# An early-fusion block on one core: half B's tokens in a bank of their own, loads in halves, last pooling scores from the sequence, and another order of calls in every queue

## The chip, the cores and the metric

One core of a Trainium2 chip runs the whole program in one launch. The metric is device time in microseconds. TensorE (PE) multiplies, VectorE (DVE), ScalarE (ACT) and GpSimd (POOL) work elementwise, SyncE (SP) issues most transfers. Each engine executes its own list of instructions in order; semaphores are the only ties between the lists.

## The reference

Eight sequences of 177 positions with 128 features: 49 image tokens and 128 text tokens. All is float32.

```python
# tokens: patches (8, 49, 768) of 16x16 pixels in three channels
x = patches @ W_patch + b_patch + pos_embed
coords, spinor = x @ W_coord + b_coord, x @ W_spinor + b_spinor
x = (coords @ W_embed + b_embed) * sum(spinor**2) + x
tokens = layernorm(x) @ W_out + b_out
h = concat([tokens, txt], axis=1)
# attention: linear, 8 heads of 16, with decay lam ** (i - j), causal
q, k, v = split(layernorm(h) @ W_qkv + b_qkv)
q, k = (elu(q) + 1) / 4, elu(k) + 1
out = (q_d . cumsum(k_d v)) / (q_d . cumsum(k_d) + 1e-6)
h = h + layernorm(out @ W_out + b_out)
# feed-forward: two experts of eight for each sequence
xn = layernorm(h)
pooled = sum(softmax(xn @ attn_w + attn_b, over positions) * xn)
g = two largest of softmax(pooled @ gate_w + gate_b), normalised
h = h + sum_e g_e * gelu(gelu(xn @ w1_e + b1_e) @ w2_e + b2_e)
```

## The kernel before

Everything is held feature-major: 128 features on the partitions, 8 x 177 = 1416 positions on the columns. The host only lays arrays out. The result of a product goes to PSUM, 8 banks of 512 float32 columns.

*Tokens.* The image tokens are worked in two halves, A (sequences 0 to 3) and B (4 to 7), of 196 columns. `embed(a)` sums six products over the 768 pixels; `coordinates`, `manifolds`, `tok_center`, `tok_variance` and `tok_project` are one or two products each, with VectorE (`add_positions`, `coordinates`, `enhance`, `tok_normalize`, `tokens_out`) and ScalarE (`spinor_square`, `manifold_bias`, `tok_square`, `tok_rstds`) between them. Half A uses banks 0 and 1, half B banks 2 and 3 (`tok_bank`, line 256).

*First layer norm and projections.* Four sets: text A and B (512 columns), image A and B (196). For each: `center_set`, `square_of_set`, `variance_set`, `log_of_set`, `rstd_of_set`, `normalize_set`, then `project_q` and `project_k`, exponent and relu of both on ScalarE (`q_parts`, `k_parts`), `elu_q`, `elu_k`, `pair_queries` and `decay_keys`. The banks stand in `SET_BANKS` (line 214).

*Attention.* One sequence at a time: `scores(b)` makes the masked score products of eight heads into banks 0 to 3 (16 matmuls, small ones on 32 rows), `mask(b)` on VectorE takes banks 0 and 1, `copy_late(b)` on ScalarE banks 2 and 3, which GpSimd masks afterwards (`mask_copies`); `values(b)` and `attend(b)` give the numerator. `scores(0)` waits for `tok_in_h` = 2 (line 1216), that is until VectorE has written the tokens of half B (line 780). The denominator comes from `running_sums` (VectorE), `multiply_sums` (GpSimd), `denominators` (one product for a group) and `den_reciprocal`; `divide(b)` joins them.

*Groups.* From the output projection on, two sequences make a group of 354 columns. `project_out`, `square_out`, `variance_out`, `rstd_out` and `residual` give h1; `center_h1`, `square_h1`, `variance_h1`, `rstd_h1`, `normalize_h1` give xn3. Pooling: `pool_scores(g)` multiplies xn3 by the pooling weights, `score_shifts` takes the maximum, `exp_pool` the exponent, `pool_group` the weighted sum, `gates` and `gate_logits` the logits, `gate_top` (nine small VectorE instructions, lines 926 to 962) the two experts, `spread_gates` brings gates and indices to all partitions, `keep_gates` stores them. For groups 1 to 3 the exponent of the gates is GpSimd's (`late_exponent`).

*Experts.* 16 units (sequence and expert). GpSimd's `fetch(u)` copies an expert's weights out of a resident array by the chosen index; `up(u)` and `down(u)` are eight matmuls each (a half unit), with `gelu_hidden` and `gelu_out` on ScalarE, and `combine` and `combine_last` on VectorE, which SP stores.

The order of the work is nothing but the order in which these small functions are called at the end of each engine's block: lines 424 to 472 for GpSimd, 553 to 700 for ScalarE, 823 to 846 and 982 to 1080 for VectorE, 1155 to 1176 and 1316 to 1447 for TensorE. `keep_warm` issues products of ones on TensorE: 10 pairs before the patches arrive and 2 after `project_out(last)`. The loads are issued at lines 364 to 370 (SP) and 476 to 478 (ACT).

## Time and profile before

| | us |
|---|---|
| median of 3 runs | 122.31 (121.77 to 124.64) |
| the profiled execution | 122.28 |
| its span, first to last instruction | 120.5 |
| TensorE busy in the span | 105.8 |

The profile is of one execution on the core; all times in it count from the start of its span. "PE" rows are matmuls, "PEld" the loading of their stationary operand, which overlaps. A row of the timeline gives start, length, engine, line, operation, output<-inputs, count, and in brackets the idle time ahead of it and what ended it. All matmuls are issued from line 1085, so they are told apart by their tiles. The ends of matmuls are modelled; the distance from one start to the next is the better measure of a product in a dense stretch.

### The profile page before, as it was taken

What the parts mean: (1) busy time and instruction counts of PE and PEld (TensorE: products, weight loads), DVE (VectorE), ACT (ScalarE), POOL (GpSimd) and SP (SyncE); (2) the same over time, 40 slices, a digit from 0 to 9 for tenths busy, and PEclk for the clock granted to TensorE, in tenths of its full rate; (3) what the DMA queues carried; (4) which work ended last, traced back from release to release, by engine and by line L of the source; (5) the groups of instructions that cost most, each with busy time, mean ns of one, the idle gap of its engine ahead of it and who ended that gap; (6) DMA issues with size and microseconds to landing.
All of it is one profiled execution on the core that took longest, in us unless ns stands there. A gap on an engine that the chain in (4) does not pass through costs nothing.

```text
span 120.5 us, 2472 instructions
## 1 busy us (share of the span) xinstructions
PE 105.8 (88%) x842; PEld 82.7 (69%) x842; DVE 67.3 (56%) x209; ACT 76.4 (63%) x185; POOL 44.4 (37%) x58
## 2 busy tenths in 40 slices
PE   5986899786999989996998979995899999999990
PEld 5964575543657756564665538594799999999980
DVE  5012566977588998677645885939555151112121
ACT  2102488954897537656764559966995677667730
POOL 2001207003936766261404059467451995000000
PEclk9999999999999999999999999999999999999999
DMA  3995999500000000000000000000010010010000
GB/s 72 381 406 184 306 393 459 240 0 0 5 5 0 5 0 0 5 0 0 0 5 0 0 0 8 3 0 0 0 30 0 30 36 0 30 33 0 30 30 30
DMA packets 3083, 8.22 MB, mean 68 GB/s; under 512 B 256, under 2 KB 2304, under 8 KB 2944
## 3 DMA queue, kind: packets, MB, share of 16 engines
q1 hardware_dynamic: 1872, 6.96, 15.0%
q10 hardware_dynamic: 1200, 1.13, 3.0%
q8 instruction: 6, 0.10, 0.4%
q14 instruction: 5, 0.04, 0.1%
HBM read 7.36 MB, written 0.72 MB: 67 GB/s over the span
## 4 chain that ended last, share of the span: by engine, by line
PE 58%; ACT 18%; DVE 10%; DMA 5%; POOL 4%; issue 3%; DVEq 0%
PE ps L1085 58%; DMA patch_in<-patches 5%; ACT hid_slots L632 2%; DVE q_pair L801 2%; DVE pool_prod L910 2%; POOL s_all L418 1%; ACT sq L599 1%; POOL s_all L420 1%; ACT sq L607 1%; ACT L678 1%; DVE score_bias L902 1%; DVE k_seq L808 1%; POOL k_dec L395 1%; ACT q_seq L504 1%; ACT den_log L585 1%
## 5 line engine op out<-in xcount | busy, mean ns | idle before, releaser
L455 POOL COPY w_slots<-expert_w 128x1029 f32 x8 | 8.5, 1094 | 9.5 <-issue 5.6
L418 POOL TENSOR_SCALAR_AFFINE_SELECT s_all<-s_all 128x256 f32<-128x256 f32 x16 | 7.0, 458 | 12.2 <-ACT s_all L580 12.2
L1085 PE MATMUL ps<-hid_slots,w_slots 128*128 128x177 f32 x64 | 11.2, 314 | 0.0
L1085 PE MATMUL ps<-sq,prm 128*128 128x354 f32 (+2 forms) x24 | 9.9, 495 | 1.4 <-ACT sq L607 0.7
L632 ACT ACTIVATE hid_slots<-ps,w_slots 128x177 f32<-128x177 f32 x32 | 10.4, 418 | 1.0 <-PE ps L1085 1.0
L1085 PE MATMUL ps<-k_sum,w_slots 128*128 128x177 f32 x64 | 10.9, 316 | 0.0
L1085 PEld LDWEIGHTS ps<-hid_slots,w_slots 128*128 128x128 f32 x64 | 10.0, 190 | 0.7 <-ACT hid_slots L632 0.5
L1085 PE MATMUL ps<-q_pair,k_dec 32*128 32x98 f32 (+1 forms) x128 | 8.6, 380 | 1.8 <-ACT sq L599 1.2
L580 ACT ACTIVATE s_all<-ps 128x904 f32<-128x904 f32 x8 | 7.4, 921 | 4.1 <-PE ps L1085 4.1
L1085 PEld LDWEIGHTS ps<-k_sum,w_slots 128*128 128x128 f32 x64 | 9.8, 190 | 0.1
L1049 DVE SCALAR_TENSOR_TENSOR rden<-eo_slots,gate_all,acc_sb 128x177 f32<-128x177 f32 x8 | 3.9, 485 | 10.6 <-ACT eo_slots L693 10.6
L409 POOL TENSOR_SCALAR h_beta<-h,prm 128x708 f32<-128x708 f32 x2 | 4.2, 2100 | 14.2 <-DVE h L780 14.2
L1085 PEld LDWEIGHTS ps<-q_pair,k_dec 32*128 32x128 f32 x128 | 5.9, 183 | 5.0 <-issue 3.2
L1042 DVE SCALAR_TENSOR_TENSOR acc_sb<-eo_slots,gate_all,q_seq 128x177 f32<-128x177 f32 x8 | 3.6, 446 | 9.8 <-ACT eo_slots L693 9.8
L1085 PEld LDWEIGHTS ps<-s_all,v_all 128*32 128x32 f32 x256 | 6.3, 109 | 3.7 <-issue 2.8
L868 DVE TENSOR_TENSOR s_all<-ps,mask_all 128x904 f32<-128x904 f32 x8 | 8.7, 1085 | 0.0
L1085 PE MATMUL ps<-s_all,v_all 128*32 128x49 f32 (+1 forms) x256 | 7.9, 262 | 0.8 <-POOL s_all L420 0.8
L1085 PEld LDWEIGHTS ps<-sq,prm 128*128 128x128 f32 x24 | 3.8, 188 | 4.6 <-ACT sq L607 2.2
L1085 PE MATMUL ps<-ones 128*128 128x177 f32 x24 | 5.8, 412 | 1.2 <-DVE ones L706 1.2
L1085 PEld LDWEIGHTS ps<-ones 128*128 128x128 f32 x24 | 5.5, 266 | 1.5 <-DVE ones L706 1.2
L1085 PE MATMUL ps<-xn,prm 128*128 128x512 f32 (+1 forms) x16 | 5.9, 480 | 0.3 <-DVE xn L785 0.3
L445 POOL TENSOR_TENSOR gl<-euler,gl 2x8 f32<-2x8 f32 x3 | 4.9, 1641 | 2.4 <-DVE gl L967 2.3
(142 smaller groups left out, 243.6 us busy)
## 6 DMA issues: line engine op xcount, KB each, us to landing
expert_w<-experts SPq DMA_DIRECT2D x1, 4116.0 KB, 12.4
out<-rden SPq DMA_DIRECT2D x8, 88.5 KB, 1.7
prm<-params SPq DMA_DIRECT2D x1, 645.0 KB, 9.1
patch_in<-patches ACTq DMA_DIRECT2D x1, 588.0 KB, 5.7
patch_in<-patches SPq DMA_DIRECT2D x1, 588.0 KB, 7.7
h<-text ACTq DMA_DIRECT2D x2, 256.0 KB, 10.1
patch_w<-w_patch SPq DMA_DIRECT2D x1, 384.0 KB, 5.5
prm<-params SPq DMA_DIRECT2D x1, 351.5 KB, 6.1
```

The lines of the kernel that those rows point to most:

```text
L409: nc.gpsimd.tensor_scalar(h_beta[:, half], h[:, half], P("attn_beta"), None, ALU.add)\
L418: nc.gpsimd.affine_select(low[:, j], low[:, j], [[0, 2], [1, LO]], ALU.is_ge, 0.0, base=0, channel_multiplier=-1).then_inc(late_masked, 1)
L445: nc.gpsimd.tensor_tensor(gl[:, g, 2, :], euler[:], gl[:, g, 4, :], ALU.pow).then_inc(gate_exp_ready, 1)
L455: nc.gpsimd.tensor_copy(w_fix[u % 8], expert_w[:, bass.ds(e, 1), :].rearrange("p a n -> p (a n)"))\
L580: nc.scalar.activation(s_all[b % 2][:, 2:4, :], score_banks(1), ACT.Identity).then_inc(copied, 1)
L632: nc.scalar.activation(hid[u % 3][:, c, :], hid_place(u, c), ACT.Gelu, bias=w_fix[u % 8][:, B1_AT + c:B1_AT + c + 1]).then_inc(hid_ready, 1)
L801: dve.tensor_tensor(pairs[:, :, half * BATCH // 2:(half + 1) * BATCH // 2, at:at + n], set_view(q_seq, s).unsqueeze(1).to_broadcast(shape) ...
L868: dve.tensor_tensor(s_all[b % 2][:, 0:2, :], score_banks(0), mask_all[:].unsqueeze(1).to_broadcast([128, 2, PAIR_COLS]), ALU.mult).then_in ...
L910: dve.scalar_tensor_tensor(out=pool_prod[:, b % 2, :], in0=bcols(xn3, b), scalar=1.0, in1=bcols(pool_exp, b), op0=ALU.mult, op1=ALU.mult, ...
L1042: dve.scalar_tensor_tensor(out=acc, in0=eo[0], scalar=gate_all[:, u:u + 1], in1=bcols(h1, b), op0=ALU.mult, op1=ALU.add).then_inc(acc_read ...
L1049: dve.scalar_tensor_tensor(out=bcols(out_sb, b), in0=eo[1], scalar=gate_all[:, u:u + 1], in1=acc, op0=ALU.mult, op1=ALU.add).then_inc(acc_ ...
L1085: return nc.tensor.matmul(*args, **kw)
```

## The change

- Loads: the patch weights and the patches of each half go in two transfers of three chunks; `embed` waits for each half of both. The parameters go in three transfers instead of two, reordered; the mean table, the table that sums the spinor and the positions are no longer loaded but written on VectorE at the start (two memsets, one of four rows, one scan). 7 warm-up pairs instead of 10.
- Banks: half B's tokens and image set B's norm and projections use the two halves of bank 6 (`POST_X`); text set B uses banks 7 and 5. `scores(0)` no longer waits for half B's tokens; `attend(0)` waits for the log of text set B.
- Last group: `last_pool_scores` multiplies h1 of group 3 by the centred pooling weights (made once, `pooling_weights`), `scale_last_scores` multiplies by the reciprocal root afterwards; this replaces `pool_scores(3)`. The variance of that group has bank 2.
- GpSimd: `add_beta(1)` moves behind `mask_copies(4)`, `fetch(2)` ahead of `late_exponent(1)`; fetches 5 and 6 wait for the last score shifts and the last pooled sums; `fetch(7)` goes behind the late exponents.
- The calls of all queues are reordered up to the eighth unit; `keep_warm(2, 2)` is gone. From there TensorE runs `down(u - 1)` behind `up(u)` instead of `down(u - 2)`.

```diff
-WARM_UPS = 10
+WARM_UPS = 7
...
-SPREAD_BANKS = (3, POST_Y, AV, AV)
+SPREAD_BANKS = (3, POST_Y, 3, 3)
...
+    return 2 if g == GROUPS - 1 else post_x(g)
...
-SET_BANKS = ((4, 5, 5, 4), (6, 7, 7, 6), (1, 0, 0, 1), (AV, AV, POST_Y, POST_X))
+SET_BANKS = ((4, 5, 5, 4), (POST_Y, AV, POST_Y, POST_Y), (1, 0, 0, 1))
...
-    if s == IMG_B and which < 2:
-        return bank(AV, SET_COLS[s], at=which * SET_COLS[s])
+    if s == IMG_B:
+        return tok_bank(1, which % 2)
...
+def tok_bank(a, which, rows=slice(0, 128)):
+
+    if a == 0:
+        return bank(which, TOK_HALF, rows)
+    return bank(POST_X, TOK_HALF, rows, at=which * TOK_HALF)
...
-    sp.dma_start(patch_w[:], w_patch).then_inc(patch_w_loaded, 16)
+    sp.dma_start(patch_w[:, 0:SPLIT, :], w_patch[:, 0:SPLIT, :]).then_inc(patch_w_loaded[0], 16)
     sp.dma_start(prm[:, 0:EARLY_COLS], params[:, 0:EARLY_COLS]).then_inc(early_params_loaded, 16)
-    sp.dma_start(patch_in[:, 1, :, :], patches[:, 1, :, :]).then_inc(patches_loaded[1], 16)
-    sp.dma_start(prm[:, EARLY_COLS:PARAM_COLS], params[:, EARLY_COLS:PARAM_COLS]).then_inc(params_loaded, 16)
+    sp.dma_start(patch_w[:, SPLIT:PATCH_CHUNKS, :], w_patch[:, SPLIT:PATCH_CHUNKS, :])\
+        .then_inc(patch_w_loaded[1], 16)
+    sp.dma_start(prm[:, EARLY_COLS:MID_COLS], params[:, EARLY_COLS:MID_COLS]).then_inc(mid_params_loaded, 16)
+    for c in range(2):
+        part = slice(c * SPLIT, (c + 1) * SPLIT)
+        sp.dma_start(patch_in[:, 1, part, :], patches[:, 1, part, :]).then_inc(patches_loaded[1][c], 16)
+    sp.dma_start(prm[:, MID_COLS:LOADED_COLS], params[:, MID_COLS:LOADED_COLS]).then_inc(params_loaded, 16)
...
     add_beta(0)
-    add_beta(1)
     multiply_sums(0)
     mask_copies(0)
     multiply_sums(1)
     mask_copies(1)
+    mask_copies(2)
     decay_keys(TEXT_B)
-    mask_copies(2)
     mask_copies(3)
     multiply_sums(2)
     mask_copies(4)
+    add_beta(1)
+    multiply_sums(3)
     mask_copies(5)
-    multiply_sums(3)
     mask_copies(6)
     mask_copies(7)
...
     pool.wait_ge(experts_loaded, 16)
     pool.wait_ge(gates_ready, 2)
     fetch(0)
     fetch(1)
+    fetch(2)
     late_exponent(1)
-    fetch(2)
     fetch(3)
     pool.wait_ge(gates_ready, 4)
-    for u in range(4, 8):
-        fetch(u)
+    fetch(4)
+    pool.wait_ge(score_bias_ready, GROUPS)
+    fetch(5)
+    pool.wait_ge(pooled_ready, GROUPS)
+    fetch(6)
     late_exponent(2)
     late_exponent(3)
+    fetch(7)
     pool.wait_ge(gates_ready, 2 * GROUPS)
     for u in range(8, UNITS):
         fetch(u)
...
+    last = GROUPS - 1
+    spinor_square(0)
+    manifold_bias(0)
+    decays()
+    square_of_set(TEXT_A)
+    tok_square(0)
+    log_of_set(TEXT_A)
+    tok_rstds(0)
+    rstd_of_set(TEXT_A)
+    q_exponent(TEXT_A)
+    square_of_set(IMG_A)
+    q_positive(TEXT_A)
+    log_of_set(IMG_A)
+    rstd_of_set(IMG_A)
+    spinor_square(1)
+    k_parts(TEXT_A)
+    q_parts(IMG_A)
+    k_parts(IMG_A)
+    square_of_set(TEXT_B)
+    manifold_bias(1)
     copy_late(0)
+    tok_square(1)
+    log_of_set(TEXT_B)
+    tok_rstds(1)
+    rstd_of_set(TEXT_B)
+    den_reciprocal(0)
+    copy_late(1)
     square_of_set(IMG_B)
     q_parts(TEXT_B)
     log_of_set(IMG_B)
     rstd_of_set(IMG_B)
+    copy_late(2)
     k_parts(TEXT_B)
+    den_reciprocal(1)
     q_parts(IMG_B)
     k_parts(IMG_B)
     copy_late(3)
     square_out(0)
     rstd_out(0)
     copy_late(4)
+    square_h1(0)
     den_reciprocal(2)
     rstd_h1(0)
+    square_out(1)
     copy_late(5)
+    rstd_out(1)
     exp_pool(0)
     den_reciprocal(3)
     square_h1(1)
+    copy_late(6)
     rstd_h1(1)
     copy_late(7)
     square_out(2)
+    exp_gate(0)
+    rstd_out(2)
     exp_pool(1)
     square_out(last)
+    square_h1(last - 1)
     rstd_out(last)
     rstd_h1(last - 1)
     nc.scalar.preload_act_table(ACT.Gelu)
     gelu_hidden(0)
+    square_h1(last)
     gelu_hidden(1)
     nc.scalar.preload_act_table_set("natural_log_exp_and_others")
     rstd_h1(last)
...
+    def pooling_weights():
+        dve.wait_ge(pool_wc_done, 1)
+        dve.tensor_tensor(pool_wc128[:], ones[:, 0:128],
+                          bank(VALUE, 1, at=SPREAD_AT).to_broadcast([128, 128]), ALU.mult)\
+            .then_inc(pool_wc_ready, 1)
+    def scale_last_scores():
+        g = GROUPS - 1
+        dve.wait_ge(last_score_done, 1)
+        dve.wait_ge(h1_rstd_ready, GROUPS)
+        dve.tensor_tensor(gcols(pool_exp, g), bank(VALUE), rstd2[:, g % 2, :], ALU.mult)\
+            .then_inc(last_score_ready, 1)
...
+    add_positions(0)
+    coordinates(0)
+    enhance(0)
+    projection_weights()
+    pair_masks()
+    tok_normalize(0)
+    normalize_set(TEXT_A)
+    decay_tables()
+    tokens_out(0)
+    add_positions(1)
+    coordinates(1)
+    elu_q(TEXT_A)
+    normalize_set(IMG_A)
+    pair_queries(TEXT_A)
+    elu_k(TEXT_A)
+    elu_q(IMG_A)
+    elu_k(IMG_A)
+    decay_keys(TEXT_A)
+    decay_keys(IMG_A)
+    pair_queries(IMG_A)
+    dve.wait_ge(v_zeroed, 3)
+    projection_bias()
+    add_value_bias(0)
+    enhance(1)
+    running_sums(0)
+    running_sums(1)
+    mask(0)
+    add_value_bias(1)
+    tok_normalize(1)
+    normalize_set(TEXT_B)
+    running_sums(2)
+    running_sums(3)
+    tokens_out(1)
+    mask(1)
+    add_value_bias(2)
+    elu_q(TEXT_B)
+    divide(0)
+    pair_queries(TEXT_B)
+    normalize_set(IMG_B)
+    mask(2)
+    divide(1)
+    elu_k(TEXT_B)
+    elu_q(IMG_B)
+    mask(3)
+    add_value_bias(3)
+    divide(2)
+    elu_k(IMG_B)
+    pair_queries(IMG_B)
+    running_sums(4)
+    running_sums(5)
+    decay_keys(IMG_B)
+    residual(0)
+    add_value_bias(4)
+    mask(4)
+    running_sums(6)
+    divide(3)
+    running_sums(7)
+    normalize_h1(0)
+    add_value_bias(5)
+    mask(5)
+    score_shifts(0)
+    divide(4)
+    add_value_bias(6)
+    residual(1)
+    pool_group(0)
+    mask(6)
+    divide(5)
+    add_value_bias(7)
+    normalize_h1(1)
+    mask(7)
+    gate_logits(0)
+    pooling_weights()
+    divide(6)
+    score_shifts(1)
+    gate_top(0)
+    divide(7)
+    residual(2)
+    keep_gates(0)
+    pool_group(1)
     residual(last)
     gate_logits(1)
+    normalize_h1(last - 1)
     shift_gates(1)
+    score_shifts(last - 1)
     sum_gates(1)
     gate_top(1)
     keep_gates(1)
+    scale_last_scores()
     normalize_h1(last)
     score_shifts(last)
     pool_group(last - 1)
     pool_group(last)
     gate_logits(last - 1)
+    shift_gates(last - 1)
+    combine(0)
     gate_logits(last)
     shift_gates(last)
+    combine_last(0)
+    combine(1)
+    combine_last(1)
     sum_gates(last - 1)
     sum_gates(last)
     gate_top(last - 1, last)
     keep_gates(last - 1)
     keep_gates(last)
     for b in range(2, BATCH):
         combine(b)
         combine_last(b)
...
+    def last_pool_scores():
+        pe.wait_ge(h1_ready, GROUPS)
+        pe.wait_ge(pool_wc_ready, 1)
+        mm(bank(VALUE), pool_wc128[:], gcols(h1, GROUPS - 1), start=True, stop=True)\
+            .then_inc(last_score_done, 1)
...
-        if u == 7:
+        if u == 3:
+            pe.wait_ge(h1_log, GROUPS)
+        if u == 9:
...
+    embed(0, 0, PATCH_CHUNKS)
+    pe.wait_ge(early_params_loaded, 16)
+    pe.wait_ge(tables_ready, 3)
+    coordinates(0)
+    manifolds(0)
+    center_set(TEXT_A)
+    tok_center(0)
+    variance_set(TEXT_A)
+    tok_variance(0)
+    embed(1, 0, PATCH_CHUNKS)
+    pe.wait_ge(mid_params_loaded, 16)
+    tok_project(0)
+    project_q(TEXT_A)
+    center_set(IMG_A)
+    coordinates(1)
+    variance_set(IMG_A)
+    project_k(TEXT_A)
+    project_q(IMG_A)
+    project_k(IMG_A)
+    center_set(TEXT_B)
+    manifolds(1)
+    values(0)
+    scores(0)
+    variance_set(TEXT_B)
+    tok_center(1)
+    values(1)
+    tok_variance(1)
+    scores(1)
+    denominators(0)
+    attend(0)
+    tok_project(1)
+    project_q(TEXT_B)
+    center_set(IMG_B)
+    values(2)
+    variance_set(IMG_B)
+    scores(2)
+    project_k(TEXT_B)
+    denominators(1)
+    attend(1)
+    project_q(IMG_B)
+    project_k(IMG_B)
+    scores(3)
+    values(3)
+    project_out(0)
+    attend(2)
+    variance_out(0)
+    attend(3)
+    values(4)
+    scores(4)
+    center_h1(0)
+    denominators(2)
+    variance_h1(0)
+    values(5)
+    attend(4)
+    scores(5)
+    project_out(1)
+    pool_scores(0)
+    variance_out(1)
+    values(6)
+    scores(6)
+    denominators(3)
+    center_h1(1)
+    attend(5)
+    values(7)
+    variance_h1(1)
+    scores(7)
+    attend(6)
+    gates(0)
+    project_out(2)
+    pool_scores(1)
+    variance_out(2)
+    attend(7)
     project_out(last)
     spread_gates(0)
+    center_h1(last - 1)
     variance_out(last)
     variance_h1(last - 1)
+    up(0)
     gates(1)
+    center_h1(last)
+    pool_scores(last - 1)
     pe.wait_ge(gate_logits_ready, 2)
     up(1)
+    last_pool_scores()
+    variance_h1(last)
+    pe.wait_ge(h1_normed, GROUPS - 1)
     down(0)
     spread_gates(1)
     up(2)
+    down(1)
     up(3)
+    up(4)
     gates(last - 1)
     gates(last)
+    up(5)
     down(2)
     down(3)
     up(6)
+    down(4)
+    down(5)
     spread_gates(last - 1)
     spread_gates(last)
     for u in range(7, UNITS):
         up(u)
+        down(u - 1)
     down(UNITS - 1)
```

## Rows read from the trace of the kernel before

**Rows 1.** The page: busy time of the engines, and the chain that ended last by engine.
```profile
PE 105.8 (88%) x842; PEld 82.7 (69%) x842; DVE 67.3 (56%) x209; ACT 76.4 (63%) x185; POOL 44.4 (37%) x58
...
PE 58%; ACT 18%; DVE 10%; DMA 5%; POOL 4%; issue 3%; DVEq 0%
```

**Rows 2.** Windows: stretch, length, busy time of each engine, granted clock, DMA share, GB/s.
```profile
29.00:85.00 56.00, 50.49 (x536) 34.32 (x536) 42.09 (x118) 38.01 (x81) 28.80 (x39) 1.00 0.01 2
...
81.10:85.00 3.90, 2.02 (x16) 1.64 (x14) 3.68 (x14) 2.47 (x6) 2.52 (x3) 1.00 0.00 0
85.00:117.40 32.40, 32.35 (x214) 31.82 (x214) 10.06 (x49) 23.39 (x72) 11.55 (x10) 1.00 0.07 20
```

**Rows 3.** Waits of TensorE: engine, line, releaser, us in total, times, longest.
```profile
PE ps L1085 <- DVE pooled L915: 1.9, 2, 1.3
```

**Rows 4.** Timeline, 6 to 21 us.
```profile
6.63 2.23 PE L1085 MATMUL ps<-patch_in,patch_w 128*128 128x196 f32 x12 [0.35 <-DMA patch_in<-patches]
...
16.80 0.45 ACT L525 ACTIVATE decay_q<-prm,lam 128x177 f32<-128x177 f32 x1
...
17.49 0.42 DVE L780 TENSOR_SCALAR h<-ps,prm 128x196 f32<-128x196 f32 x1 [0.15 <-PE ps L1085]
...
19.57 1.00 DVE L741 TENSOR_SCALAR decay_pair<-decay_q,pair_mask 128x177 f32<-128x177 f32 x2
```

**Rows 5.** Windows of the first transfers, columns as in rows 2.
```profile
0.00:3.80 3.80, 2.57 (x9) 2.57 (x10) 1.65 (x7) 1.28 (x1) 0.66 (x5) 1.00 0.44 128
3.80:5.00 1.20, 1.20 (x6) 1.20 (x5) 0.00 (x0) 0.00 (x0) 0.00 (x0) 1.00 1.03 418
5.00:5.50 0.50, 0.50 (x5) 0.50 (x4) 0.00 (x0) 0.00 (x0) 0.00 (x0) 1.00 0.95 356
```

**Rows 6.** Timeline, 21 to 30 us: VectorE, and the first scores.
```profile
21.38 0.36 DVE L785 TENSOR_TENSOR xn<-ps,rstd 128x196 f32<-128x196 f32 x1 [0.21 <-ACT rstd L495]
...
23.39 0.35 DVE L764 TENSOR_TENSOR patch_in<-patch_in,ps 128x196 f32<-128x196 f32 x1
...
25.99 0.36 DVE L813 TENSOR_TENSOR k_dec<-k_seq,decay_k 128x196 f32<-128x196 f32 x1
...
29.07 1.07 PE L1085 MATMUL ps<-q_pair,k_dec 32*128 32x354 f32 x16 [0.61 <-DVE h L780]
```

**Rows 7.** Timeline of TensorE, 43 to 59 us, dense stretches.
```profile
43.91 0.71 PE L1085 MATMUL ps<-prm,xn 128*128 128x128 f32 x4
44.45 0.76 PE L1085 MATMUL ps<-sq,prm 128*128 128x354 f32 x2
...
56.17 1.07 PE L1085 MATMUL ps<-q_pair,k_dec 32*128 32x354 f32 x16 [1.19 <-ACT sq L599]
57.18 0.98 PE L1085 MATMUL ps<-s_all,v_all 128*32 128x177 f32 x32
58.09 0.86 PE L1085 MATMUL ps<-qk_sum,prm 128*128 128x354 f32 x2
58.79 0.76 PE L1085 MATMUL ps<-q_seq,prm 128*128 128x354 f32 x2
```

**Rows 8.** Timeline of VectorE: first and last of the gate selection of group 0.
```profile
66.60 0.14 DVE L932 RECIPROCAL gl<-gl 2x1 f32<-2x1 f32 x1
...
67.91 0.23 DVE L959 TENSOR_TENSOR gate_rows<-prm,gate_cat 2x4 f32<-2x4 f32 x2
```

**Rows 9.** Timeline, 74 to 84 us.
```profile
74.64 2.02 POOL L455 COPY w_slots<-expert_w 128x1029 f32 x2
...
75.15 1.53 DVE L935 TENSOR_TENSOR gl<-gl 2x8 f32<-2x8 f32 x1
...
83.41 1.28 ACT L686 ACT_TABLE_LOAD   x1
```

**Rows 10.** Loads of ones, 1.2 to 4.2 us and all: count, ns min/median/max, starts, forms.
```profile
L1085 PEld LDWEIGHTS ps<-ones x11: 288/337/338, 1.2 to 4.0; 128*128 128x128 f32 x11
...
L1085 PEld LDWEIGHTS ps<-ones x24: 187/303/338, 1.2 to 67.7; 128*128 128x128 f32 x24
```

More of the change, by code:

```diff
@@ L254, in set_decay @@
             return part.unsqueeze(1).to_broadcast([128, BATCH // 2, part.shape[1]])
-        def tok_bank(a, which):
-            return bank(2 * a + which, TOK_HALF)
-        patch_w_loaded = sem("patch_w_loaded")
+        def tok_bank(a, which, rows=slice(0, 128)):
+            if a == 0:
+                return bank(which, TOK_HALF, rows)
+            return bank(POST_X, TOK_HALF, rows, at=which * TOK_HALF)
+        patch_w_loaded = [sem(f"patch_w_loaded{n}") for n in range(2)]
+        mid_params_loaded = sem("mid_params_loaded")
+        tables_ready = sem("tables_ready")
+        position_ready = sem("position_ready")
         early_params_loaded = sem("early_params_loaded")
-        patches_loaded = [sem(f"patches_loaded{n}") for n in range(2)]
+        patches_loaded = [[sem(f"patches_loaded{n}_{c}") for c in range(2)] for n in range(2)]
         params_loaded = sem("params_loaded")
@@ L475, in _ @@
         def _(act):
-            nc.scalar.dma_start(patch_in[:, 0, :, :], patches[:, 0, :, :]).then_inc(patches_loaded[0], 16)
+            for c in range(2):
+                part = slice(c * SPLIT, (c + 1) * SPLIT)
+                nc.scalar.dma_start(patch_in[:, 0, part, :], patches[:, 0, part, :]).then_inc(patches_loaded[0][c], 16)
             nc.scalar.dma_start(set_view(h, TEXT_A), text[:, 0:BATCH // 2, :]).then_inc(text_loaded[0], 16)
@@ L1295, in gates @@
                 elif g == GROUPS - 2:
-                    pe.wait_ge(pool_exp_ready, BATCH)
+                    pe.wait_ge(last_score_ready, 1)
+                if g == 0:
+                    mm(bank(VALUE, 1, at=SPREAD_AT), center, P("pool_w"), start=True, stop=True)\
+                        .then_inc(pool_wc_done, 1)
                 mm(bank(GATE_BANKS[g], EXPERTS, slice(0, PER), at=GATES_AT[g]), pooled[:, PER * g:PER * g + PER], P("gate"),
@@ L1394, in up, with down @@
                         product.then_inc(up_done, 1)
-            def down(u, first=0, end=HID_CHUNKS):
+            def down(u):
                 pe.wait_ge(hid_ready, u * HID_CHUNKS + HID_CHUNKS)
@@ L1406, in down @@
                     pe.wait_ge(eo_ready, u - 1)
-                for c in range(first, end):
+                for c in range(HID_CHUNKS):
                     product = mm(out_place(u), w_fix[u % 8][:, W2_AT + 128 * c:W2_AT + 128 * (c + 1)],
                                  hid[u % 3][:, c, :], start=(c == 0), stop=(c == HID_CHUNKS - 1))
-                if end == HID_CHUNKS:
-                    product.then_inc(down_done, 1)
+                product.then_inc(down_done, 1)
+            embed(0, 0, PATCH_CHUNKS)
```

330 lines of the change are left out of this document (75 added, 255 removed).

## The prediction

> **What bounds the kernel now.** First the page's engine line and the chain that ended last: TensorE is busy 88% of the span and 58% of the chain is TensorE work; ScalarE has 18%, VectorE 10% [rows 1]. So the question is not which engine is slow but where TensorE waits. The windows say where: from 85.0 to 117.4 us it is busy 32.35 of 32.40 us, from 29 to 85 us only 50.5 of 56.0, and in the last piece of that, 81.1 to 85, 2.02 of 3.90 [rows 2]. The end follows from when the dense stretch starts. At 85.07 us TensorE has 26 half units left (12 of up, 14 of down) and two gate spreads; it needs 32.3 us for them and nothing else matters. A change gains what it moves that point forward, plus what it moves out of the stretch.
>
> The list of waits of TensorE names the largest single one: 1.9 us on the pooled sums of the last two groups, all of it just before 85 us [rows 3].
>
> **The start: transfers in halves.** The first product starts at 6.63 us, when patches and patch weights are in [rows 4]. By the DMA windows 0.128 x 3.8 = 0.49 MB had moved by 3.8 us, 0.49 + 0.418 x 1.2 = 0.99 MB by 5.0, and 1.17 MB by 5.5 [rows 5]. The two transfers hold 0.602 + 0.393 = 0.995 MB, so their bytes were through at 5.0 and the signals came about 1.4 us later. With halves, the first 0.50 MB are through at 3.8 us: signal near 5.2. The second halves come behind the early parameters on SP (181.5 KB now), so 1.18 MB must be through: 5.5 + 1.4 = 6.9, say 7.0. Six products run before that, six after (half of 2.23 us [rows 4]): the embedding ends at 8.1 instead of 8.87 us. Bounds: 7.4 (second halves as early as the whole ones now) and 8.9 (first halves no earlier). Warm-ups fall from 10 pairs to 7; at the pace of the first ones they end near 5.2 and cover the wait. The new table writes on VectorE (two memsets of 128 columns, a 32-row one, a scan of 177) run before 6 us, where VectorE has nothing else; their price is nothing, and 1 us at most if they ran after it.
>
> The Trainium skill, "DMA: Bandwidth & Descriptors", section "Bandwidth", speaks against it: transfers should be batched to 1 MiB or more, a transfer costing about 2 us plus its bytes at 436 GB/s. By that page a 294 KB half alone would take an estimated 2.7 us and be in by 3.5; taken one behind the other, four more transfers would cost 8 us, but the engines' share of 0.95 to 1.03 in [rows 5] shows them overlapping.
>
> **From the embedding to the first scores.** ScalarE now runs the decay tables (four instructions, 1.2 us from 16.35 to 17.58, the third in [rows 4]) before the square of the text, about 0.45 us too late for the latter; VectorE runs the two decay-pair products (1.00 us [rows 4]) before it writes the tokens of half A, some 0.5 us more. The tokens came 17.91 - 8.87 = 9.04 us after the embedding [rows 4]; now 8.1 + 9.04 + 0.95 = 18.1, so the gain of the start is spent here, bounds -1 to +0.3 us. It comes back after: the variance of the image set goes ahead of a text projection on TensorE, the square of the spinor behind the root on ScalarE, and the normalisation of image set A, at 21.38 now [rows 6], moves to about 20.5. VectorE works from there to the last decayed key at 26.35 almost without a gap, and two of its instructions, the enhancement of half B (0.71 us from 23.39, the first in [rows 6]), leave that stretch. 26.35 - 0.71 - 0.85 = 24.8; the new order puts a pair product last and waits once for ScalarE, so 25.2.
>
> Now the scores of sequence 0 start at 29.07, released by the write of half B's tokens (tile h, line 780) [rows 6]: half B's banks 2 and 3 are score banks, and the wait is for those. With half B in bank 6 that wait is gone and the next one is VectorE's: 25.3 us. Bounds 24.8 and 26.4 (VectorE's end where it is now). So 3.8 us earlier, but the products of half B and text set B are then still to do.
>
> **From the first scores to the dense stretch.** I count TensorE's work there at its own pace, start to start: scores 1.01 us (56.17 to 57.18), attention 0.91 (to 58.09), a product over a group's 354 columns 0.70 (to 58.79), values 0.54 (43.91 to 44.45) [rows 7]; by columns 0.9 for 512 and 0.36 for 196 (estimates from the 0.70). A half unit is 32.35 us less 0.6 for the spreads over 26: 1.22 [rows 2]. Before, from 29.07: eight sequences of 2.46 less the first values, 19.1; four groups of six products, 16.8; text and image sets B, two of 512 and four of 196 columns, 3.2; gates and spreads 0.9; four keep-warm products 0.75 (at 0.19); six half units 7.3. Sum 48.1, so the point would be at 77.2; it is at 85.07, 7.9 us of waits and drains. After: 48.1 + 0.9 + 3 x 0.36 (variance of text B, three products of the second tokens) - 0.75 + 0.3 (centred pooling weights) = 49.6, from 25.3: 74.9.
>
> What is left of the 7.9? Gone are 1.9 us for the pooled sums [rows 3]: the scores of the last group come from the sequence itself and no longer need its normalisation, and up(4) stands before those gates and covers them. Gone is 1.19 us before scores of sequence 6 (releaser: the log of the output variance, line 599) [rows 7], since that log now precedes the exponents on ScalarE. New is one: VectorE's gate selection for group 0 (nine instructions, 66.60 to 68.14, 1.5 us [rows 8]) now stands ahead of the division of sequence 7, for which the last output projection waits; the attention of sequence 7 hides a third, 1.2 us are left. The remaining handovers (a 354-column result to ScalarE and back, ten of them, 0.05 to 0.25 us each where TensorE's next call is the receiver) I put at 2.0. So 3.2 of waits: the point comes at 78.1. Bounds: 1.2 (only the new one) and 7.9 (as many as now).
>
> **The dense stretch.** 78.1 + 32.3 = 110.4. Two waits are added inside. up(5) needs unit 2's hidden values; ScalarE reaches them after the last exponents, a table load of 1.28 us [rows 9] and one unit of Gelu: TensorE waits 0.6. The selection for groups 2 and 3 stands behind four combines on VectorE, so it ends near 87.8 while TensorE asks for it at 87.0: 0.8. Both between 0 and 2 us. Last, collisions: VectorE's 2x8 product took 1.53 us at 75.15, ending with two GpSimd weight copies (74.64 to 76.66) [rows 9]. Three such delays cost 2.8 us there now; fetches 5 and 6 wait for the end of that work in the change, and I leave 0.4 for what remains. TensorE ends at 110.4 + 1.4 + 0.4 = 112.2. The tail after it is unchanged: 120.5 - 117.36 = 3.1, and 122.28 - 120.5 = 1.8 around the span: **117.1 us**. The profiled execution's 122.28 is the median's 122.31 but for 0.03, so the forecast stands for the median.
>
> **Rivals.**
> *The waits come back in the queues.* The moved second half lies in front of masks and divisions on VectorE. VectorE is busy 42.1 of 56 us between 29 and 85 [rows 2], 75%; with enhancement, token norm, token write and text normalisation (2.6 us) in a stretch of 52.8 it has 85%. Then scores wait for masks, and half of the 4.7 us of waits that I remove stays: 117.1 + 2.4 = 119.5. Against it: TensorE's order puts other work of its own at those places.
> *Halves land no earlier*, as 16 engines move the same bytes: the embedding ends at 8.9, and 117.1 + 0.8 = 117.9.
> *The late gate chain.* Fetch 8 needs the gates of all groups; if the two exponents on GpSimd and the selection behind four combines take 2 us longer, TensorE has nothing else: 119.1.
> *The clock (slower).* In the warm-ups from 1.2 to 4.2 us weight loads took 337 ns, while the shortest of all on that tile took 187 [rows 10], the two levels of 1.2 and 2.4 GHz, though the windows print a granted clock of 1.00 [rows 5]. The rise came while the warm-up still ran. With 14 instead of 20 products, and halves that land late, TensorE may stand idle between warm-up and embedding and work at the lower level until 25 us. Its products on the chain there are 10.3 us by the durations above (two embeddings of 2.2, three of 512 columns, nine of 196); at 337 over 190 ns they cost 7.9 more: 117.1 + 7.9 = 125.0. It turns slower than before from 5.2 us of such price, that is from 6.7 us of chain work at the lower level. Against it: waits of 0.6 to 0.9 us between 8.9 and 25 us show no granted clock under 1.00 after them, and the long figure does not come back.
> The Trainium skill, "TensorE: Matmul & The Clock Gate", part 1, says that the throttled state is the default and that idling returns to it; this trace shows the first, and no return.
>
> **Chances.** Forecast 0.60 (115.0 to 118.4); halves no earlier 0.10; waits in the queues 0.18; gate chain 0.07; clock 0.05. The range leaves the clock, the worst of the queue case and the best waits outside: 114.8 to 120.0. Two per cent, 2.4 us, is about what a measurement of this kernel tells from no change; below 119.9 lie the first two, half of the third and most of the fourth, somewhat less for what I can't see: faster 0.80, same 0.14, slower 0.06.
>
> **What would show it.** Right: first product near 5.2 and embedding end near 8.1; first scores at 25 to 26.4, no wait on tile h; no wait on the pooled sums; up(0) near 67 instead of 71.94; dense from about 78. Wrong: weight loads of 337 ns after 6 us; scores of sequences 1 to 4 waiting on VectorE's masks; TensorE idle over 2 us before the last two spreads; first scores after 27.

## The result, and the profile after

The changed kernel takes 120.53 us (119.33 to 121.01) beside 123.23 for the kernel before on the same chip: ratio 0.9859, 95% interval 0.9811 to 0.9907. This ratio and those below leave out the slow runs of either kernel, those over 1.5% above its fastest (here 124.15 and 124.64 of the kernel before), while the medians take in all. That is a gain, but of 1.4% where I had forecast 117.1 us, or 4.3%, and the time lies outside my range of 114.8 to 120.0. The profiled execution took 120.98 us, its span 119.0.

The page of the changed kernel: engines, granted TensorE clock over 40 slices, and the chain by engine (before: [rows 1]).

```profile
PE 107.0 (90%) x834; PEld 82.2 (69%) x834; DVE 67.5 (57%) x215; ACT 74.9 (63%) x185; POOL 44.2 (37%) x58
...
PEclk9999999976999999999999999999999999999997
...
PE 63%; ACT 14%; DVE 8%; issue 6%; DMA 4%; POOL 2%; SPq 1%; DVEq 0%; POOLq 0%; ACTq 0%
```

TensorE is busy for 107.0 us, before for 105.8, and more of the chain is TensorE's, as wanted. The line PEclk gives the granted clock, the share of its full rate at which TensorE was let run, in tenths; new is a dip in two slices near 25 us. The timeline of TensorE there, with the two halves of the first embedding at the top (before: [rows 4, 6]):

```profile
5.29 1.16 PE L1148 MATMUL ps<-patch_in,patch_w 128*128 128x196 f32 x6
6.63 1.23 PE L1148 MATMUL ps<-patch_in,patch_w 128*128 128x196 f32 x6 [0.19 <-DMA patch_w<-w_patch]
...
25.13 1.62 PE L1148 MATMUL ps<-q_pair,k_dec 32*128 32x354 f32 x16 [0.86 <-DVE q_pair L843]
26.68 2.08 PE L1148 MATMUL ps<-sq,mean_tab 128*128 128x512 f32 x2
...
30.19 1.07 PE L1148 MATMUL ps<-q_pair,k_dec 32*128 32x354 f32 x16
```

Windows over that place (columns as in [rows 2]):

```profile
24.00:25.00 1.00, 0.27 (x2) 0.08 (x1) 1.00 (x4) 0.08 (x1) 0.00 (x0) 1.00 0.00 0
25.00:26.00 1.00, 0.87 (x8) 0.75 (x12) 0.96 (x5) 0.00 (x0) 0.00 (x0) 0.76 0.00 0
26.00:27.00 1.00, 1.00 (x13) 0.75 (x6) 1.00 (x4) 0.18 (x1) 0.00 (x0) 0.50 0.06 16
27.00:28.00 1.00, 1.00 (x2) 0.48 (x2) 0.94 (x1) 0.74 (x1) 0.88 (x1) 0.50 0.03 8
28.00:29.00 1.00, 1.00 (x3) 0.48 (x3) 0.00 (x0) 0.00 (x0) 1.00 (x4) 0.54 0.00 0
29.00:30.00 1.00, 1.00 (x8) 0.79 (x6) 0.28 (x1) 0.73 (x2) 0.34 (x1) 1.00 0.00 0
```

The first scores start at 25.13, nearly 4 us earlier than before, as forecast. TensorE was idle for 0.86 us ahead of them and busy for 0.27 of the microsecond from 24 us; then the granted clock is 0.50, the 1.2 GHz level, for some 3 us. The scores last 1.62 instead of 1.07 us, the 512-column variance 2.08 instead of 1.13.

This does not happen in every execution. In the four runs of the result two had a granted clock of 0.98 to 0.986 and took 121.0, two had 1.0 and took 119.33 and 120.09. The waits of TensorE in the changed kernel (the largest that remain behind the first scores, before: [rows 3]):

```profile
PE ps L1148 <- ACT hid_slots L645: 1.1, 1, 1.1
PE ps L1148 <- DVE q_pair L843: 0.9, 1, 0.9
PE ps L1148 <- DVE att L893: 0.8, 1, 0.8
PE ps L1148 <- DVE q_seq L905: 0.8, 1, 0.8
...
PE ps L1148 <- POOL s_all L447: 0.4, 1, 0.4
...
PE ps L1148 <- DVE k_dec L855: 0.3, 1, 0.3
PE ps L1148 <- ACT sq L612: 0.3, 1, 0.3
```

The waits for the pooled sums and for the tokens of half B are gone. So there were two theories for the missing 3.4 us: the clock, or the waits and TensorE's own work between 25 and 80 us. The experiments were to part them, and to price the parts of the change.

### The profile page after: what moved, and what is told of

It is laid out like the page before. It is cut to its first block, busy times and chain, and to the rows that moved or that the text cites. A ratio compares the mean times of both kernels' runs of the same rounds, so it can differ in the third digit from the quotient of the medians.

```text
span 119.0 us, 2475 instructions
## 1 busy us (share of the span) xinstructions
PE 107.0 (90%) x834; PEld 82.2 (69%) x834; DVE 67.5 (57%) x215; ACT 74.9 (63%) x185; POOL 44.2 (37%) x58
## 3 DMA queue, kind: packets, MB, share of 16 engines
q10 hardware_dynamic: 1344, 1.13, 3.0%
## 4 chain that ended last, share of the span: by engine, by line
PE 63%; ACT 14%; DVE 8%; issue 6%; DMA 4%; POOL 2%; SPq 1%; DVEq 0%; POOLq 0%; ACTq 0%
PE ps L1148 63%; DMA patch_w<-w_patch 4%; ACT hid_slots L645 2%; DVE q_seq L905 1%; ACT L722 1%; ACT L718 1%; POOL s_all L445 1%; ACT sq L612 1%; ACT k_exp L549 1%; ACT q_exp L536 1%; DVE score_neg_max L935 1%; ACT qk_sum L635 1%; DVE k_sum L862 1%; POOL qk_sum L429 1%; ACT k_seq L551 1%
## 5 line engine op out<-in xcount | busy, mean ns | idle before, releaser
L1032 DVE SCALAR_TENSOR_TENSOR rden<-eo_slots,gate_all,acc_sb 128x177 f32<-128x177 f32 x8 | 5.1, 637 | 12.5 <-ACT eo_slots L729 12.5
L1148 PE MATMUL ps<-sq,mean_tab 128*128 128x354 f32 (+2 forms) x24 | 11.0, 542 | 0.6 <-ACT sq L519 0.4
L1148 PE MATMUL ps<-q_pair,k_dec 32*128 32x98 f32 (+1 forms) x128 | 9.1, 401 | 1.5 <-DVE q_pair L843 0.9
L1148 PEld LDWEIGHTS ps<-q_pair,k_dec 32*128 32x128 f32 x128 | 6.4, 192 | 4.7 <-issue 3.3
L429 POOL TENSOR_TENSOR qk_sum<-q_seq,k_sum 128x354 f32<-128x354 f32 x4 | 3.7, 936 | 13.6 <-DVE k_sum L862 13.6
L1148 PE MATMUL ps<-s_all,v_all 128*32 128x177 f32 (+1 forms) x256 | 7.9, 262 | 0.5 <-POOL s_all L447 0.4
L645 ACT ACTIVATE hid_slots<-ps,patch_in 128x177 f32<-128x177 f32 x16 | 5.2, 409 | 3.8 <-PE ps L1148 3.8
L1148 PEld LDWEIGHTS ps<-sq,mean_tab 128*128 128x128 f32 x24 | 3.9, 199 | 4.3 <-ACT sq L519 1.3
L1148 PE MATMUL ps<-k_sum,q_pair 128*128 128x177 f32 x32 | 5.5, 316 | 1.1 <-ACT hid_slots L645 1.1
L645 ACT ACTIVATE hid_slots<-ps,q_pair 128x177 f32<-128x177 f32 x16 | 5.3, 442 | 1.6 <-PE ps L1148 1.6
```

The source lines that it names most:

```text
L429: nc.gpsimd.tensor_tensor(gcols(qk_sum, g), gcols(q_seq, g), gcols(k_sum, g), ALU.mult).then_inc(qk_sum_ready, 1)
L645: nc.scalar.activation(hid[u % 3][:, c, :], hid_place(u, c), ACT.Gelu, bias=w_fix[u % 8][:, B1_AT + c:B1_AT + c + 1]).then_inc(hid_ready, 1)
L1032: dve.scalar_tensor_tensor(out=bcols(out_sb, b), in0=eo[1], scalar=gate_all[:, u:u + 1], in1=acc, op0=ALU.mult, op1=ALU.add).then_inc(acc_ ...
L1148: return nc.tensor.matmul(*args, **kw)
```

## Experiments

All ratios are to runs of the kernel before beside them on the same chip. Runs a, b, c and d had a chip each; the medians of the kernel before there were 122.43 to 122.54. "Fill" is two pairs of products of ones ahead of the first scores, which write a bank that nobody reads.

| run | median, us | ratio (95%) | runs below a granted clock of 1.0 |
|---|---|---|---|
| a0: changed, again | 120.24 | 0.980 (0.975 to 0.985) | 1 of 6 |
| a1: + fill | 119.54 | 0.975 (0.972 to 0.979) | 0 of 6 |
| a2: 10 warm-up pairs, no fill | 121.78 | 0.986 (0.978 to 0.994) | 5 of 6 |
| a3: division ahead, no fill | 121.25 | 0.992 (0.986 to 0.998) | 6 of 6 |
| b1: a1, whole transfers | 120.62 | 0.988 (0.985 to 0.991) | 2 of 6 |
| b2: a1, half B ahead of the scores | 126.36 | 1.033 (1.028 to 1.038) | 6 of 6 |
| b3: a1, second copy held | 120.44 | 0.985 (0.980 to 0.991) | 2 of 6 |
| b4: before + fill | 122.65 | 1.003 (1.001 to 1.006) | 4 of 12 |
| c1: a1, third copy held | 119.00 | 0.974 (0.971 to 0.977) | 1 of 7 |
| c2: c1, gates of group 0 earlier | 118.68 | 0.972 (0.968 to 0.976) | 1 of 6 |
| c3: a1, last pooling scores undone | 122.44 | 0.997 (0.992 to 1.002) | 12 of 12 |
| c4: a1, up(4) behind the gates | 119.50 | 0.978 (0.974 to 0.983) | 0 of 6 |
| d1: before + fill at the pooled sums | 123.31 | 1.012 (1.008 to 1.016) | 2 of 6 |
| d2: c2 without fill | 119.59 | 0.980 (0.975 to 0.984) | 6 of 6 |

**The clock: a0, a1, a2.** The changed kernel once more, with a fill, and with the old number of warm-ups.

```diff
 values(0)
+keep_warm(2, 2)      # a1
 scores(0)
...
-WARM_UPS = 7
+WARM_UPS = 10        # a2
```

> The changed kernel again, beside the others. Its profile showed TensorE without work from 24.3 to 25.1 us, ahead of the first scores, and then a granted clock of 0.50 from 25.5 to 28.8 us; two of its four runs had a mean clock of 0.98 and a span of 119.0 us, two had 1.00 and 117.5. Clock theory: again two kinds of runs, 1.5 us apart, and a ratio near 0.985. Rival, that the spread has nothing to do with the clock: the spans do not sort by clock.

> Two pairs of products of ones (0.76 us) are put into the wait before the first scores, into bank 2, which is free there. Clock theory: no stretch under 1.00 in the profile, first scores still at 25.1 us, second scores at 28.5 instead of 30.2, and every run as the better ones of the changed kernel: span 117.5, ratio 0.973 to 0.977. Rival (the fall comes from the shorter warm-up or from the chip, not from this wait): the clock falls as often as without, ratio 0.985.

> The changed kernel with 10 pairs of warm-up products instead of 7. Rival (the shorter warm-up is what brings the clock down later): clock 1.00 in all runs, ratio 0.975. Clock theory with the wait before the scores as its place: the clock still falls in about half of the runs, and the embedding starts later by the six products, 0.5 us at most; ratio 0.985 to 0.99.

In a0 the spans sort by clock, 117.4 to 117.9 us at 1.0 and 118.9 below it, but the times do not: 1.7 to 2.7 us lie around the span, and a run with the full clock took 120.64. With the fill all six runs had the full clock and the spread shrank to 119.32 to 119.75; beside one of six without it, that alone proves little. More warm-ups did not help: the profiled run of a2 shows a clock of 0.50 at the same place of the work. They also start the embedding at 6.96 us instead of 5.52 in a0, more than the 0.5 us expected. The granted clock in pages of this and later runs, two without the fill and two with it:

```profile
PEclk9999999995999999999999999999999999999998
PEclk9999999986999999999999999999999999999998
PEclk9999999999999999999999999999999999999999
PEclk9998599999999999999999999999999999999998
```

These are a2 and d2, then c2 and c1. Of the five profiles without a fill in this order (the result, a0, a2, a3, d2) four have the fall at the first scores, of the seven with it none. So the short warm-up is not the cause. The thin stretch ahead of the first scores, where TensorE has little to do, brings the fall, but not each time: a0 was busy for 0.32 of the microsecond from 24 us, then idle for 0.87, and kept its clock. What decides between the two is not shown. c1 shows a fall at another place, from about 11 to 14 us, behind idle times of 0.57, 0.68 and 0.60 us around the embedding, which the fill does not cover.

a0 also gave a profile of the unchanged kernel at the full clock, 119.40 us with a span of 117.4. It is the one to hold the forecast against. The first scores, the fifth up unit (from which on 26 half units are left, as from 85.07 us before) and the last products, and windows between them:

```profile
25.19 1.07 PE L1148 MATMUL ps<-q_pair,k_dec 32*128 32x354 f32 x16 [0.87 <-DVE q_pair L843]
...
80.19 1.37 PE L1148 MATMUL ps<-k_sum,q_pair 128*128 128x177 f32 x8
...
111.34 2.85 PE L1148 MATMUL ps<-hid_slots,patch_in 128*128 128x177 f32 x16
```

```profile
25.19:80.19 55.00, 52.13 (x539) 35.44 (x539) 41.29 (x121) 38.73 (x85) 25.57 (x37) 1.00 0.01 2
80.19:114.20 34.01, 32.89 (x218) 31.85 (x216) 12.39 (x53) 23.75 (x72) 14.47 (x13) 1.00 0.06 17
```

The fall at the scores therefore explains some 1.6 us (the second scores at 30.19 in the profiled run of the result, at 28.61 here) and only in some runs. Some 2.3 us of the miss are there at the full clock: 119.4, not 117.1. That is one of the fastest of the seven full-clock runs of the result and a0: their spans differ by 0.5 us, their times, 119.33 to 120.64, by more, as the time around the span differs.

**The parts that were to gain: b1, b2, c3, c4.** Each undoes one part on top of the fill.

```diff
-sp.dma_start(patch_w[:, 0:SPLIT, :], ...)   # and the second half, and both of the patches
+sp.dma_start(patch_w[:], w_patch)           # b1; WARM_UPS = 10
...
+tok_center(1); variance_set(TEXT_B); keep_warm(2, 2); tok_variance(1); tok_project(1)
+keep_warm(2, 2)
 scores(0)                                   # b2; the same on ScalarE and VectorE
...
-mm(bank(VALUE), pool_wc128[:], gcols(h1, GROUPS - 1), ...)
+mm(bank(VALUE), pool_w128[:], gcols(xn3, GROUPS - 1), ...)   # c3, behind down(1)
...
-up(4); gates(last - 1); gates(last); up(5)
+gates(last - 1); gates(last); up(4); up(5)  # c4
```

> The changed kernel with the fill products, but the patches of each half and the patch weights in whole transfers again, and 10 warm-up pairs. If the halves give what I put on them: first product at about 6.6 instead of 5.3 us, embedding done near 8.8 instead of 7.9, first scores 0.7 to 0.9 later (about 25.9), and the total at 120.2 to 120.4 beside 119.5. If something else (the text chain, ScalarE or VectorE) sets the first scores anyway, the first scores stay at 25.2 and the total at 119.5.

The first case: first product at 6.68, first scores at 26.10 instead of 25.15, total 120.62 beside 119.54, the profiled span 118.3 beside 117.3. What the start gains reaches the end undiminished. But the 1.0 us is not the price of the halves alone, as the 10 warm-up pairs came back with the whole transfers. TensorE at the start of b1, and the landings of patch weights and patches, counted from their issue at 0.80 us; last the landings of the two halves of the weights in the changed kernel, issued at 0.80 and 1.75:

```profile
1.23 5.61 PE L1142 MATMUL ps<-ones 128*128 128x177 f32 x20 [1.23 <-DVE ones L736]
6.68 2.15 PE L1142 MATMUL ps<-patch_in,patch_w 128*128 128x196 f32 x12
...
patch_in<-patches ACTq DMA_DIRECT2D x1, 588.0 KB, 5.4
patch_w<-w_patch SPq DMA_DIRECT2D x1, 384.0 KB, 5.2
...
DMA to landing us min/median/max: 3.7/4.2/4.7
```

The whole transfers of b1 were in at 6.2 us; its warm-up held TensorE for another half microsecond. And a2, with halves and 10 pairs, has its first scores at 26.38, no earlier than b1. So halves and shorter warm-up are worth 1.0 us together; from these landings I estimate half of it for each, but whole transfers with 7 pairs were not run.

> The changed kernel with the fill products, half B still in its spare bank, but its norm and projection put ahead of the first scores again in all queues. If the new order gives the main gain: first scores at about 29 us (4 later) with some 2.1 us of products fewer behind them, so about 121.6 beside 119.5. If only the idle time in the middle counts and it comes back wherever the work is put, about 119.6.

The sign of the first, with more than its size: the first scores came at 33.08, TensorE waiting 1.88 and 1.73 us for the steps of half B's norm, with a granted clock of 0.50 in between. b2 is not the order of before, where the enhancement of half B stood earlier on VectorE; it shows that this chain must not stand ahead of the scores, not what the new order is worth.

> The changed kernel with the fill products, but the pooling scores of the last group made from its normalised sequence again (product behind down(1), no scaling on VectorE). If the scores from the sequence are worth what their wait was: last exponents about 1.3 us later, second table load and unit 2's Gelu 1.3 later, the wait ahead of up(5) 1.07 + 1.3 = 2.4, total near 120.8 beside 119.5. If that stretch has slack, 119.5 to 119.8.

The direction was right, the size not: 122.44 where I expected 120.8. The timeline of TensorE in c3, and windows over it:

```profile
82.71 0.20 PE L1147 MATMUL ps<-prm,pooled 128*2 128x8 f32 x2
83.68 0.20 PE L1147 MATMUL ps<-prm,pooled 128*2 128x8 f32 x2 [0.77 <-DVE pooled L952]
84.89 1.70 PE L1147 MATMUL ps<-k_sum,q_pair 128*128 128x177 f32 x8 [1.01 <-ACT hid_slots L645]
86.38 4.03 PE L1147 MATMUL ps<-hid_slots,w_slots 128*128 128x177 f32 x16
```

```profile
83.00:85.00 2.00, 0.31 (x3) 0.23 (x4) 1.04 (x7) 1.99 (x7) 0.82 (x2) 1.00 0.00 0
85.00:87.00 2.00, 2.00 (x11) 2.00 (x12) 1.22 (x5) 2.00 (x9) 2.00 (x2) 0.73 0.00 0
87.00:89.00 2.00, 2.00 (x8) 2.00 (x8) 0.06 (x1) 0.75 (x4) 2.00 (x3) 0.50 0.15 45
89.00:91.00 2.00, 2.00 (x14) 2.00 (x14) 0.41 (x2) 1.89 (x6) 0.66 (x1) 0.91 0.00 0
```

TensorE was busy 0.31 of 2 us, and then ran 16 products in 4.03 us that take 2.58 elsewhere. All twelve runs lost some of their clock; the one that lost least (0.996) took 120.59, near the 120.8 I had expected, with a span of 118.7 beside 117.6 for the median of c4 on the same chip. So the scores from the sequence save about 1 us of waits, and with it, as the profile has it, a fall of the clock behind these waits.

> The changed kernel with the fill products, but up(4) behind the gates of groups 2 and 3 again. If up(4) in front is worth the wait for the pooled sums that it covers: a wait of some 1.3 us before these gates and a total of 120.8. If ScalarE's table load and unit 2's Gelu set the end of this stretch anyway: the wait of 1.07 ahead of up(5) goes as the new one comes, and the total stays within 0.3 of 119.5.

The second case: TensorE waits 1.11 us for the pooled sums, the wait of 1.07 ahead of up(5) is gone, and the time is the same. The place of up(4) earns nothing; ScalarE's table load and unit 2's Gelu set the end of this stretch either way.

**The waits that appeared: a3, b3, c1, c2.**

```diff
-gate_top(0); divide(7)
+divide(7); gate_top(0)                      # a3, without fill
...
 fetch(0)
+pool.wait_ge(h1_ready, GROUPS)              # b3, late_exponent(1) ahead of fetch(2); c1: ahead of fetch(2)
 fetch(1)
...
-pool.wait_ge(score_bias_ready, GROUPS)      # b3, c1: fetch(5) behind the wait for pooled_ready
...
-attend(6); gates(0)
+gates(0); attend(6)                         # c2; also exp_gate(0) ahead of square_out(2),
-project_out(last); spread_gates(0)          #     gate_top(0) ahead of score_shifts(1)
+spread_gates(0); project_out(last)
```

> The division of the last sequence goes ahead of the gate selection of group 0 on VectorE. In the profile TensorE waited 0.75 us for that division at 66.8 us. Theory that this wait lies on the path to the dense stretch: 0.6 to 0.8 us less than the changed kernel, ratio 0.979. Rival (the stretch after it is set by ScalarE's table loads and the last group's chain, which start from the gate selection or the weights): 0 to 0.2 us less.

The wait came back: the one for the division fell only from 0.75 to 0.53 us, TensorE now waits 0.59 for the gate rows and 0.82 instead of 0.76 for VectorE's next write of h1. In the profiled run the clock falls here too, after a fall at the first scores:

```profile
66.73 0.86 PE L1148 MATMUL ps<-att,w_out_c 128*128 128x354 f32 x2 [0.53 <-DVE att L893]
68.18 0.38 PE L1148 MATMUL ps<-gate_rows,ones 2*128 2x8 f32 x2 [0.59 <-DVE gate_rows L996]
69.38 0.86 PE L1148 MATMUL ps<-q_seq,prm 128*128 128x354 f32 x2 [0.82 <-DVE q_seq L905]
70.08 2.44 PE L1148 MATMUL ps<-sq,mean_tab 128*128 128x354 f32 x4
```

Four products of 354 columns take 2.44 us instead of 1.58. The kernel before had its two keep-warm pairs just here.

The other wait of 0.8 us, for line 905, is a collision. The changed kernel, timelines of VectorE and of GpSimd, and the same write of h1 in the kernel before (line 887):

```profile
70.58 0.58 DVE L901 SCALAR_TENSOR_TENSOR q_exp<-ps,out_stat,rstd 128x354 f32<-128x354 f32 x1 [1.58 <-ACT rstd L615]
71.28 1.34 DVE L905 SCALAR_TENSOR_TENSOR q_seq<-q_exp,prm,h_beta 128x354 f32<-128x354 f32 x1
```

```profile
69.23 3.01 POOL L465 COPY w_slots<-expert_w 128x1029 f32 x3 [5.47 <-issue]
...
70.59 2.33 POOL L455 COPY w_slots<-expert_w 128x1029 f32 x2 [5.62 <-issue]
71.35 0.67 DVE L887 SCALAR_TENSOR_TENSOR q_seq<-q_exp,prm,h_beta 128x354 f32<-128x354 f32 x1
```

Line 905 takes 0.59 in the other groups; here it lasts 1.34, to 72.62, while the third copy ends at 72.24. Line 901 ran beside the same copies and took its usual 0.58. The difference between them is that 905 reads two tensors from SBUF and 901 reads one of its two from PSUM. The Trainium skill, "SBUF — State Buffer", section "Who interferes with whom", says that a VectorE instruction with two SBUF inputs contends with a GpSimd instruction that reads SBUF; both rows agree. The kernel before shows that it can go the other way: its line 887 took 0.67 us, and there the second copy was drawn out, to 1.34 us from 1.04.

> The changed kernel with the fill products; the second expert copy on GpSimd waits until the h1 of the last group is written, the sixth until the last pooled sums. If the copies that run beside VectorE stretch its write of h1 (1.33 us instead of 0.59): line 905 takes about 0.6, the wait of 0.75 before the centring of the last group goes, and the total falls by 0.5 to 0.9 to 118.6 to 119.0. If the time comes back (TensorE then waits for expert weights or for the second gates): 119.5.

> The changed kernel with the fill products; on GpSimd the third expert copy (not the second) waits for the h1 of the last group, and the sixth for the last pooled sums. If the collision of copies with VectorE's write of h1 is worth its wait and came back in the earlier attempt only because copies then ran beside the selection for group 1: line 905 near 0.6, the wait of 0.75 ahead of the last centring gone, no wait of TensorE for the second gate rows, total 118.6 to 119.0 beside 119.5. If copies cost their time wherever they stand: 119.5 or more.

In b3 and c1 no copy runs beside line 905; it takes 0.59 and the wait for it is gone, so the collision is the cause of that wait. But in b3 the copies then ran beside the selection of group 1, and TensorE waited 1.03 us for its rows: no gain. (Its 120.44 is 0.9 above a1; in the profiles 0.4 of that is there at the first scores already.) With only the third copy held (c1) that wait is 0.62 and the one ahead of up(5) 0.71 instead of 1.07: 119.0, 0.5 less than a1 on another chip (the median spans at the full clock, 117.05 and 117.55, say the same), the upper end of what I expected. The new wait for the gate rows I had excluded is there.

> The same, and the gate selection of group 0 moved half a step earlier as a whole: its product ahead of the attention of sequence 6, its exponent ahead of the square of group 2, the selection ahead of the score maxima of group 1, and its spread ahead of the last output projection. If the wait of 0.75 before the last output projection is the selection standing in front of the division: about 0.35 of it remains (the division itself, 0.32 after the attention), partly under the spread, and the total is 0.4 to 0.7 lower than without it, 118.1 to 118.5. If it moves on as it did when the division alone was put first: no gain.

c2 keeps 0.22 of the wait for the division; two of 0.32 and 0.17 for line 905 appear. 118.68 is 0.3 below c1, a little less than expected, and the best version: it beats the kernel before by 2.8% and the changed one by 0.8% (ratio of a0) to 1.4% (ratio of the result).

**Whose clock falls where: b4, d1, d2.**

```diff
 variance_set(TEXT_B)
+keep_warm(1, AV)     # b4, kernel before
 tok_project(1)
+keep_warm(2, AV)     # b4
 scores(0)
...
 up(3)
+keep_warm(3, AV)     # d1, kernel before
 gates(last - 1)
+keep_warm(1, AV)     # d1
 gates(last)
...
 values(0)
-keep_warm(2, 2)      # d2, from c2
 scores(0)
```

> The kernel before with three pairs of fill products around its thin place ahead of the first scores. If the lower clock in part of its runs comes from that thin place: all runs at a granted clock of 1.0, 122.1 to 122.6, none at .986; the changed kernel with its fill then stands at 119.5 / 122.3 = 0.977 with nothing of the clock in it. If the clock has another place or cause: about half of the runs stay at .986 and 123.6 to 124.8.

> The kernel before with four pairs of fill products where TensorE waits for the pooled sums (three ahead of the gates of group 2, one ahead of those of group 3). If the lower clock in about half of its runs comes from these waits (1.28 and 0.60 us): all runs at a granted clock of 1.0 and 122.1 to 122.6. If from elsewhere: about half at .986 and near 124.4, as with the fill ahead of the first scores.

> The best version so far (copies held, gate selection of group 0 earlier) without the fill products ahead of the first scores. If the fill keeps the clock: some of the runs below 1.0 and 1 to 2 us longer, the others at 118.6. If the fill does nothing (the runs without it were 7 of 10 at full clock, those with it in five kernels 30 of 38): as many at full clock as with it, and 118.4 to 118.8.

The kernel before lost some clock in 25 of its 57 runs beside the experiments, with spans of 121.8 to 123.3 instead of 119.6 to 120.5. A fill ahead of its first scores changed nothing (b4: 4 of 12 near 122.7), so my expectation for b4 was wrong. With the fill at the pooled sums no span of d1 exceeded 121.4, which points to that place; but no profile of the kernel before with the lower clock is at hand, so it is not shown. In d1 2.4 to 2.8 us lie around the span, in the kernel before 1.8 to 2.2; this, and a span at the full clock that is 0.6 longer, makes its median the higher one. Why more lies around the span stays open. d2 is the clearer test of the fill ahead of the scores: without it all six runs fell below 1.0, with it (c2, on another chip) one of six, and 119.59 stands against 118.68.

## Why the prediction was wrong

Held against the profile at the full clock (a0), my steps were:

| step | forecast | a0 or after |
|---|---|---|
| first product | 5.2 | 5.3 |
| embedding done | 8.1 | 7.9 |
| first scores | 25.3 | 25.2 |
| 26 half units left | 78.1 | 80.2 |
| TensorE's end | 112.2 | 114.2 |
| time | 117.1 | 119.4 |

*The start* was right to 0.2 us at each landmark, in part by luck. I had the first halves in at 5.2; they were in at 4.5 (weights) and 4.7 us (patches), later than the 3.5 estimated there. What held the first product until 5.3 was the warm-up, which I had ending near 5.2. In c1 the warm-up ended sooner and the first product came at 4.82. The spent gain was smaller than I put it: tokens of half A at 17.0 to 17.4, not 18.1.

*The step that failed* is "So 3.2 of waits". I had taken 48.1 us of work from 56.0 us and called the rest, 7.9, waits and drains that a new order can remove. But the window I quoted says that TensorE was busy for 50.5 of these 56.0 us [rows 2]: only 5.5 were idle. The other 2.4 are TensorE's own time by the profile, which my start-to-start paces from dense stretches left out, and they went nowhere. Counted by kind between 29.07 and 85.07 us of the trace before, start to start less the idle time, the group's products took 17.8 us where I had 16.8, the half units 7.9 for 7.3, the sequences 19.6 for 19.1, gates and spreads 1.3 for 0.9. A product of 354 columns between scores and attention, for one, takes 0.80 us to the next start, not 0.70:

```profile
38.46 0.86 PE L1085 MATMUL ps<-qk_sum,prm 128*128 128x354 f32 x2
39.26 0.98 PE L1085 MATMUL ps<-s_all,v_all 128*32 128x177 f32 x32
```

After the change it is busy for 52.1 of 55.0: 1.6 more than before, just the 1.5 that I had computed for added and dropped products, and idle for 2.9. So 52.1 + 2.9 = 55.0 stands where I had 49.6 + 3.2 = 52.8. The sum of the idle time was well guessed, in part by luck, as its parts show below; the base was not. Starting from the busy time of the window, the same reasoning gives 50.5 + 1.5 + 3.2 = 55.2, and a total of 119.5.

*The waits inside it.* The one of the gate selection ahead of the division came where I had put it, at 0.75 instead of 1.2. Not foreseen was 0.75 for line 905: I had left 0.4 for all collisions, in the dense stretch, and asked only where fetches 5 and 6 went, not which VectorE instruction the first three now meet, one behind the other. Small ones for GpSimd's masks (0.4), the decayed keys (0.3) and the output norm (0.3) replaced the hand-overs I had in mind.

*The dense stretch* took 34.0 us, where I had 34.1 (32.3, the two waits and the collisions). The wait ahead of up(5) was 1.07 instead of 0.6; there was none ahead of the last spreads. That up(4) covers the pooled sums was true and worth nothing (c4). That the scores from the sequence take about 1 us of waits away is true by c3; what they leave is ScalarE's table load and unit 2's Gelu, the 1.07.

*The rivals.* "The waits come back in the queues" gives 119.5, which is near the time at the full clock, but for another reason in the main: VectorE did not hold back the scores behind its masks. The clock did fall, in part of the runs, but mostly not where I put it and never at that price: the clock line of the page is full up to 25 us, and the price 1.6 us instead of 7.9. Only c1's profile has a fall in the stretch that I meant, between 11 and 14 us. Against a fall I had named waits of 0.6 to 0.9 us before 25 us; read again in the trace, the longer ones are 0.56 to 0.70, all shorter than the 0.86 that the change leaves. Together base and clock make the measured result, with the time around the span, put at 1.8 us, which was 1.7 to 2.7 in the ten runs of the changed kernel: 119.3 to 120.6 at the full clock, up to 121.0 without.
